# Unit rows by VectorE, upper parts by ScalarE, FFN results scaled by VectorE, and a PSUM bank per task in the last two iterations

## What was changed

The product into qk_unit goes from GpSimd to VectorE and the separate VectorE product into the upper parts goes away; ScalarE copies qk_unit into the upper parts instead. The FFN result goes from PSUM to SBUF by a VectorE multiplication with the scale, where ScalarE copied it and GpSimd multiplied; GpSimd still adds it. In iterations 8 and 9 the four banks of the scores join the ring as banks 3 to 6, TensorE's work is listed anew, and VectorE scales and adds the results of both last pairs.

```diff
-WARM = (14, 14)
+WARM = (14, 14, 6, 5)
...
+    RING, NBANK = 3, 7
+    LAST_BANK_OF = ({"out0": 2, "ffn2": 1, "ffn3": 3, "ffn4": 0, "ffn5": 4, "turn2": 2, "y0": 5, "y1": 6, "ffn0": 1, "ffn1": 3},
+                    {"ffn2": 0, "ffn3": 4, "ffn4": 2, "ffn5": 1, "y0": 3, "y1": 0})
...
+        bank += [score_ps[i][:, 4 * half:4 * half + 4, :].rearrange("p h n -> p (h n)") for i in range(2) for half in range(2)]
...
@@ GpSimd, add_y; its qk_norm and both calls of it are removed @@
-                nc.gpsimd.tensor_tensor(y_sb[:, e, :], y_sb[:, e, :], down_scale[:], ALU.mult).then_inc(y_scaled, 1)
-                pool.wait_ge(y_scaled, done + 1)
                 nc.gpsimd.tensor_tensor(tile_of(done), tile_of(done), y_sb[:, e, :], ALU.add).then_inc(result_ready, 1)
...
@@ ScalarE; drain_y is removed @@
+            def qk_hi(p, e):
...
+                act.wait_ge(unit_ready, b + 3)
+                if since(b, -1):
+                    act.wait_ge(stacked, 32 * (b + 2))
+                nc.scalar.copy(qk_parts[:, :, 0, :], qk_unit[:]).then_inc(qk_hi_ready, 1)
...
                 exp_octet(p, 1, 0)
+                if not (isinstance(p, int) and p == FIRST):
+                    qk_hi(p, 0)
                 tanh_chunk(p, 2, 5)
...
                 context_hi(p + 1, 0)
+                if isinstance(p, int) and p == PAIRS:
+                    turn2_hi(p)
                 upper(p, 2, 5)
...
-                drain_y(p, 1)
                 tanh_chunk(p, 1, 0)
+                qk_hi(p, 1)
                 tanh_chunk(p, 1, 1)
...
@@ VectorE; qk_upper becomes qk_norm @@
-                nc.vector.tensor_tensor(qk_parts[:, :, 0, :], qk_raw[:], root_y[:, 0:2 * H].unsqueeze(2).to_broadcast([P, 2 * H, HD]),
-                                        ALU.mult).then_inc(qk_hi_ready, 1)
+                    dve.wait_ge(qk_lo_ready, b + 2)
+                nc.vector.tensor_tensor(qk_unit[:], qk_raw[:], root_y[:, 0:2 * H].unsqueeze(2).to_broadcast([P, 2 * H, HD]),
+                                        ALU.mult).then_inc(unit_ready, 1)
...
+            def scale_y(p, e):
...
+                dve.wait_ge(filled[k], m)
+                dve.wait_ge(result_ready, done + 1)
+                nc.vector.tensor_tensor(y_sb[:, e, :], bank[k][:, 0:D], down_scale[:], ALU.mult).then_inc(drained[k], 1)
...
                 if isinstance(p, int) and p == PAIRS:
                     up(p, 2, 2)
-                    roots(p, 0, 1, 2)
+                    roots(p, 0, 1, 7)
+                    normalize2(p, 0)
                     gate(p, 2, 3)
-                    roots(p, 0, 3, 3)
                     up(p, 2, 3)
-                    roots(p, 0, 4, 7)
-                    normalize2(p, 0)
                     gate(p, 2, 4)
                     up(p, 2, 4)
+                    turn2_lo(p)
...
-                    roots(p, 1, 5, 7)
+                    roots(p, 1, 5, 6)
+                    scale_y(p, 0)
+                    roots(p, 1, 7, 7)
                 normalize2(p, 1)
+                qk_norm(p, 1)
+                scale_y(p, 1)
                 normalize(p, 1)
-
                 weight_pieces(p, 1, 0)
-                qk_upper(p, 1)
...
@@ TensorE; iterations 8 and 9 become one list, down_part does the chunks given for both tiles @@
+            def last_pairs(wide_weights):
+
+                p = PAIRS
+                weigh(p, 0, 0)
+                out_rows(p, 0)
+                for j in (2, 3, 4, 5):
+                    chunk(p, j, wide_weights)
+                down_part(p, (0, 1, 2), wide_weights)
+                keep_warm(WARM[2])
+                turn2(p)
+                keep_warm(WARM[3])
+                chunk(p, 0, wide_weights)
+                down_part(p, (3, 4), wide_weights)
+                chunk(p, 1, wide_weights)
+                down_part(p, (5,), wide_weights)
+                for j in (2, 3, 4, 5):
+                    chunk(p + 1, j, wide_weights)
+                down_part(p + 1, (0, 1, 2, 3), wide_weights)
+                down_part(p + 1, (4,), wide_weights)
+                down_part(p + 1, (5,), wide_weights)
```

More of the change, by code:

```diff
@@ L132, in build_program, with bank_of @@
     TASKS = list(BANK_OF)
-    NBANK = 3
+    RING, NBANK = 3, 7
+    LAST_BANK_OF = ({"out0": 2, "ffn2": 1, "ffn3": 3, "ffn4": 0, "ffn5": 4, "turn2": 2, "y0": 5, "y1": 6, "ffn0": 1, "ffn1": 3},
+                    {"ffn2": 0, "ffn3": 4, "ffn4": 2, "ffn5": 1, "y0": 3, "y1": 0})
+    def bank_of(p, task):
+        if isinstance(p, int) and p >= PAIRS:
+            return LAST_BANK_OF[p - PAIRS].get(task, BANK_OF[task])
+        return BANK_OF[task]
     def exists(p, task):
@@ L146, in use @@
     def use(p, task):
-        pos, in_bank = TASKS.index(task), BANK_OF[task]
+        pos, in_bank = TASKS.index(task), bank_of(p, task)
         q = p if isinstance(p, int) else FIRST_STEADY
         n = sum(exists(i, other) for i in range(FIRST, q + 1) for k, other in enumerate(TASKS)
-                if BANK_OF[other] == in_bank and (i < q or k <= pos))
+                if bank_of(i, other) == in_bank and (i < q or k <= pos))
         each = list(BANK_OF.values()).count(in_bank)
@@ L233, in build_program @@
         pv_ps = stack.enter_context(nc.psum_tensor("pv_ps", [P, 512], F32))
-        bank = [stack.enter_context(nc.psum_tensor(f"bank{i}", [P, 512], F32)) for i in range(NBANK)]
+        bank = [stack.enter_context(nc.psum_tensor(f"bank{i}", [P, 512], F32)) for i in range(RING)]
+        bank += [score_ps[i][:, 4 * half:4 * half + 4, :].rearrange("p h n -> p (h n)") for i in range(2) for half in range(2)]
         w_loaded = [sem(f"w_loaded{i}") for i in range(3)]
@@ L301, in build_program @@
         h_lo_ready = sem("h_lo_ready")
-        y_scaled = sem("y_scaled")
         last_y_scaled = sem("last_y_scaled")
@@ L509, in add_y @@
             def add_y(p, e):
-                if isinstance(p, int) and p == PAIRS + 1:
+                if isinstance(p, int) and p >= PAIRS:
                     return
@@ L540, in iteration @@
                 context_lo(p, 1)
-                qk_norm(p, 0)
                 split_chunks(p, 2, (2,))
@@ L549, in iteration @@
                 context_lo(p + 1, 0)
-                qk_norm(p, 1)
                 split_qk(p, 1)
@@ L656, in copy_qk @@
                         act.wait_ge(unit_ready, b + 2)
-                        act.wait_ge(qk_hi_ready, b + 2)
                     nc.scalar.copy(qk_raw[:].rearrange("p h d -> p (h d)"), bank[k][:]).then_inc(drained[k], 1)
-            def drain_y(p, e):
-                task = f"y{e}"
-                if not here(p, task):
+            def qk_hi(p, e):
+                b = 2 * p + e
+                if not has_tile(p, b + 2) or isinstance(b, int) and b == -2:
                     return
[L665 to L671, removed]
+                act.wait_ge(unit_ready, b + 3)
+                if since(b, -1):
+                    act.wait_ge(stacked, 32 * (b + 2))
+                nc.scalar.copy(qk_parts[:, :, 0, :], qk_unit[:]).then_inc(qk_hi_ready, 1)
             def tanh_chunk(p, q, j):
@@ L781, in iteration @@
                     power_ffn(2)
-                turn2_hi(p)
-                drain_y(p, 0)
+                if not (isinstance(p, int) and p == PAIRS):
+                    turn2_hi(p)
                 exp_octet(p, 1, 3)
-                drain_y(p, 1)
                 tanh_chunk(p, 1, 0)
+                qk_hi(p, 1)
                 tanh_chunk(p, 1, 1)
@@ L943, in sum_squares, with qk_norm @@
                                             ALU.add).then_inc(sums_ready, 1)
-            def qk_upper(p, e):
+            def qk_norm(p, e):
                 b = 2 * p + e
@@ L953, in qk_upper @@
                 if since(b, -1):
-                    dve.wait_ge(stacked, 32 * (b + 2))
-                nc.vector.tensor_tensor(qk_parts[:, :, 0, :], qk_raw[:], root_y[:, 0:2 * H].unsqueeze(2).to_broadcast([P, 2 * H, HD]),
-                                        ALU.mult).then_inc(qk_hi_ready, 1)
+                    dve.wait_ge(qk_lo_ready, b + 2)
+                nc.vector.tensor_tensor(qk_unit[:], qk_raw[:], root_y[:, 0:2 * H].unsqueeze(2).to_broadcast([P, 2 * H, HD]),
+                                        ALU.mult).then_inc(unit_ready, 1)
             def qk_double(p, e):
@@ L1053, in turn2_lo, with add_last_pairs @@
                                         ALU.subtract).then_inc(drained[k], 1)
[L1055 to L1064, removed]
+            def scale_y(p, e):
+                task = f"y{e}"
+                if not here(p, task) or isinstance(p, int) and p >= PAIRS:
+                    return
+                k, m = use(p, task)
+                done = 2 * (p - 2) + e
+                dve.wait_ge(filled[k], m)
+                dve.wait_ge(result_ready, done + 1)
+                nc.vector.tensor_tensor(y_sb[:, e, :], bank[k][:, 0:D], down_scale[:], ALU.mult).then_inc(drained[k], 1)
+            def add_last_pairs():
```

(50 more changed lines are left out.)

## The computation

```python
q = rmsnorm((layernorm(x) @ Wq.T) by head);  k = rmsnorm((ctx @ Wk.T) by head);  v = ctx @ Wv.T
x = x + tanh(g_xattn) * softmax(q k^T / sqrt(8)) v
n = layernorm(x)
h = silu(n @ Wgate.T) * (n @ Wup.T)          # 704 columns, six chunks of at most 128
x = x + tanh(g_ffn) * (h @ Wdown.T)          # W = (int - 128) * scale of the row
```

## The kernel as it stood

| what | value |
|---|---|
| median of three runs | 254.87 us |
| profiled execution, its time | 252.63 us |
| profiled execution, its span | 250.4 us |
| mean granted TensorE clock | 0.923 |
| busy: TensorE, VectorE, ScalarE, GpSimd | 209.6, 193.1, 165.0, 121.9 us |
| TensorE busy from 145 to 160 us, and from 220 to 235 us | 14.78 and 9.37 of 15 us |
| granted clock from 145 to 160 us, and from 220 to 235 us | 1.00 and 0.80 |

### Profiler output for the unedited kernel

How to read it: one execution, slowest core, us unless ns; L and a number is a source line. 1 busy time by engine, 2 the same in 40 slices (tenths; PEclk the granted TensorE clock), 3 DMA queues, 4 the chain that set the end, 5 groups by cost and what they waited for, 6 DMA issues and landing times.

```text
span 250.4 us, 7077 instructions
## 1 busy us (share of the span) xinstructions
PE 209.6 (84%) x2536; PEld 171.3 (68%) x2536; DVE 193.1 (77%) x574; ACT 165.0 (66%) x311; POOL 121.9 (49%) x160
## 2 busy tenths in 40 slices
PE   7694875688399899979997999799998998982973
PEld 7592753466178687849885888588777876862963
DVE  4799499798976989696959795969698977686163
ACT  4458599466258886785588768755987588553260
POOL 6211343423424645755484649462946473644442
PEclk9996599589779999997999999979999999997699
DMA  5999405040807040604050405040623150000001
GB/s 168 286 395 339 94 3 85 5 82 7 86 3 86 1 86 1 130 3 84 3 127 0 83 0 126 0 83 1 63 65 67 19 116 16 23 23 0 21 22 45
DMA packets 39692, 17.82 MB, mean 71 GB/s; under 512 B 32752, under 2 KB 39024, under 8 KB 39536
## 3 DMA queue, kind: packets, MB, share of 16 engines
q1 hardware_dynamic: 39664, 17.45, 31.3%
HBM read 7.48 MB, written 2.10 MB: 38 GB/s over the span
## 4 chain that ended last, share of the span: by engine, by line
DVE 36%; PE 27%; issue 17%; POOL 8%; ACT 6%; DMA 2%; SPq 2%; DVEq 1%; POOLq 0%; ACTq 0%
PE bank L1326 8%; PE pv_ps L1294 5%; PE bank L1421 4%; PE bank L1392 4%; DVE sums L942 4%; DVE hidden L1034 3%; DVE qk_parts L955 3%; DVE silu L1018 3%; POOL y_sb L516 2%; DMA w_raw<-w_qkv_dram 2%; POOL x_all L507 2%; PE bank L1362 2%; PE score_ps L1275 2%; DVE root_y L811 2%; DVE root_y L903 2%
## 5 line engine op out<-in xcount | busy, mean ns | idle before, releaser
L594 ACT ACTIVATE probs<-score_ps 128x1024 f32<-128x1024 f32 x64 | 66.1, 1035 | 5.8 <-PE score_ps L1275 5.8
L1294 PE MATMUL pv_ps<-probs,v_blocks 128*32 128x128 f32 x1024 | 43.3, 287 | 8.8 <-ACT probs L594 5.9
L1392 PE MATMUL bank<-x_hi,gu_hi 128*128 128x256 f32 x176 | 46.8, 301 | 2.0 <-DVE hidden L1034 2.0
L530 POOL TENSOR_TENSOR qk_unit<-qk_raw,root_y 128x512 f32<-128x512 f32 x15 | 17.4, 1158 | 57.7 <-DVE root_y L815 57.7
L1392 PE MATMUL bank<-x_lo,gu_hi 128*128 128x256 f32 x176 | 44.0, 285 | 0.0
L488 POOL TENSOR_TENSOR h_lo<-hidden,h_hi 128x256 fp32r<-128x256 f32 x40 | 31.3, 794 | 15.9 <-ACT h_hi L697 15.9
L1392 PEld LDWEIGHTS bank<-x_hi,gu_hi 128*128 128x128 f32 x176 | 34.3, 195 | 6.1 <-issue 2.6
L1294 PEld LDWEIGHTS pv_ps<-probs,v_blocks 128*32 128x32 f32 x1024 | 25.0, 112 | 16.3 <-ACT probs L594 9.1
L1326 PE MATMUL bank<-w_hi,xc_hi 128*128 128x256 f32 x96 | 31.7, 330 | 3.5 <-POOL w_lo L559 1.8
L1392 PEld LDWEIGHTS bank<-x_lo,gu_hi 128*128 128x128 f32 x176 | 34.3, 195 | 0.0
L686 ACT ACTIVATE tanh_g<-bank,half_gate 128x256 f32<-128x256 f32 (+1 forms) x48 | 22.7, 472 | 17.3 <-PE bank L1392 15.5
(11 more groups left out here) (105 smaller groups left out, 440.6 us busy)
## 6 DMA issues: line engine op xcount, KB each, us to landing
out_dram<-x_all SPq DMA_DIRECT2D x16, 128.0 KB, 2.0
gu_int<-w_gu_dram SPq DMA_DIRECT2D x1, 1536.0 KB, 8.8
x_all<-x_dram SPq DMA_DIRECT2D x1, 1280.0 KB, 14.4
ctx_sb<-ctx_dram SPq DMA_DIRECT2D x1, 1280.0 KB, 17.5
w_raw<-w_qkv_dram SPq DMA_DIRECT2D x3, 256.0 KB, 3.3
dn_int<-w_dn_dram SPq DMA_DIRECT2D x1, 768.0 KB, 10.1
x_all<-x_dram SPq DMA_DIRECT2D x2, 256.0 KB, 5.3
ctx_sb<-ctx_dram SPq DMA_DIRECT2D x1, 512.0 KB, 6.5
```

The lines of the kernel that those rows point to most:

```text
L594: nc.scalar.activation(probs[:, t % 2, :], score_ps[t % 2][:].rearrange("p h n -> p (h n)"), ACT.Exp, scale=float(HD) ** 0.5 / UNIT ** 2). ...
L1294: last = nc.tensor.matmul(pv_ps[BLOCK * quadrant:BLOCK * (quadrant + 1), region * P:(region + 1) * P], v_blocks[:, e, h * BLOCK:(h + 1) * ...
L1392: last = nc.tensor.matmul(bank[k][:, a * TOK:(a + 1) * TOK], w[:, j, a, c, :], xx[:, c, :], start=(n == 1), stop=(n == (4 if wide_weights ...
```

## Expected

In the middle TensorE is close to full, its idle time hanging on a VectorE chain; in the tail it waits for buffers. 254.9 - 2.5 (middle) - 5 (tail) = 247.4 us, range 243.5 to 251.8.

## Timing with the edit

Run time went down by 3.8%.

The kernel after takes 244.62 us (243.53 to 245.82, four runs) where the kernel before, on the same chip, took 254.38 (252.96 to 255.37). The ratio is 0.962, with a 95% interval from 0.955 to 0.969: 9.8 us faster.

The account below looks back on a forecast made before the run.

Parts of the forecast that it names:

- the middle: Iterations where TensorE is close to full, its idle time hanging on a VectorE chain: about seven gain 0.3 to 0.5 us each, 2.5 us.
- the tail: The end, where TensorE waits for buffers: own banks, ungated root steps and split down products gain 5 us.
- VectorE held up by GpSimd: Middle: during GpSimd's unit rows x1n takes 1.36 us, undisturbed 0.48, delaying the hidden chunk that frees a bank.
- The scalings: Middle: GpSimd loses two scalings of 0.74 us ahead of the attention add; VectorE gets two of about 0.4 us.
- the first chunk of the last pair: Tail: would start near 230.7 instead of 235.64, 5 us sooner, with x1n about 1 and x_lo about 1.5 us sooner.
- the 11 warming products: Tail: counted, with more work on VectorE, against the gain; no size of their own given.
- The way to slower: ScalarE's copies and VectorE's scalings delay tanh and gates, 1 us in each of seven iterations: 256.5 us; chance of slower 0.08.

Follow-up runs that it names:

- the moves between engines alone: The kernel after with banks, order and final additions of iterations 8 and 9 as before, without the 11 warming products: 248.32 us, ratio 0.979.
- the tail alone: The kernel before with the new banks, order, warming products and final additions of iterations 8 and 9: 249.74 us, ratio 0.985.

## Review

### Why the prediction was right, and which term was too small

**The outcome and its main cause.** The forecast was 7.5 us, 2.5 in the middle and 5 in the tail; the kernel became 9.8 us faster, 254.4 to 244.6, by two gains that are independent: the moves between engines alone gave 5.6 us, the new list and banks of the last two iterations alone 4.2. Of the moves, one matters: GpSimd no longer multiplies the unit rows at the moment when VectorE normalizes a tile. With a product of the same shape put back on GpSimd at that moment, whose result nothing uses, the kernel took 253.9 us, as long as before, though the new tail was still there. That the loss is more than the 5.6 us fits the product's length, 1.36 us against 1.16 for the unit rows, and that the unit rows now stand on VectorE behind the held operation.

**VectorE held up by GpSimd.** The forecast read from the trace that the tile's normalization for the FFN takes 1.36 us while GpSimd multiplies and 0.48 otherwise, and that the next hidden chunk of the FFN, whose VectorE step frees a PSUM bank, is late for it. That was right, and incomplete: for the second tile of a pair the next normalization, that of x for the attention, was held instead (1.31 us). After the change the sixteen normalizations for the FFN take 8.2 us, before 15.5, with the spare product 20.3. Twelve operations that GpSimd's unit rows held before, and twelve that the spare product held, lasted 1.19 to 1.62 us, and every one ended 0.27 to 0.29 us after GpSimd's. The Trainium skill, page "SBUF — State Buffer", section "SBUF: two separate sides", says that VectorE, with two inputs in SBUF, and GpSimd, where it reads SBUF, share a port pair by an exclusive lock, so that the loser blocks for the whole instruction; the traces agree, by these 0.27 to 0.29 us. How much of the lost time is the held VectorE and how much GpSimd's own time isn't shown to the last microsecond. But from 100 to 205 us TensorE waits for no GpSimd result in any of these kernels, and its waits for VectorE's hidden chunks are 6.1 us before, 2.7 after and 5.3 with the spare product.

**The middle's size was the mis-sized term.** The forecast gave it 0.3 to 0.5 us in each of seven iterations, 2.5 us in all; the moves alone measured 5.6. It discounted the shorter operation because the statistics that follow wait for other things almost as long. But the held operation is itself on the way to the bank: the three pairs of tiles in the loop went from 25.81 to 24.13 us on average, 1.7 us each. Nor was the gain spread over seven iterations: the pair ahead of these three took 24.70 us before and 24.71 after, and those behind them gained 0.4. Of the 1.7 us, about 0.7 is TensorE's clock, which the forecast didn't price in the middle at all. In the kernel before, TensorE waits 1.84 us of four for banks in a pair, and in two of the three pairs its clock then falls to 1.2 GHz, which makes the 18 products of queries, keys and values take 3.85 us in place of 2.38. In the kernels with the middle as before, pairs with such a fall took 26.1 to 26.3 us, pairs without 24.9 to 25.3. Warming products (of the identity, whose result nothing uses) put into TensorE's waits for banks held the clock at 2.4 GHz and brought the loop to 25.15 us a pair; the other 1.0 us a pair goes with the moves.

**The scalings.** The forecast named GpSimd's two scalings ahead of the attention add as a second source, since they stood in the chain of waits. With the scaling put back to ScalarE and GpSimd the kernel took 244.4 us, the same as after, though VectorE's statistics then waited 18.2 us in all for the attention add and not 12.9. So a wait on the chain can be filled by another that ends as late; which one does here wasn't read from the traces.

**The tail.** The forecast was 5 us; alone it measured 4.2, and 5.3 in the two traces. The parts came near what was worked out, in part by luck: from the last copy of weighted values, the normalization starts 0.9 us sooner (forecast 1), the lower part x_lo of its transpose 1.9 (forecast 1.5), and the first chunk of the last pair 4.9 (forecast 5; 10.93 us after that copy, not 15.78). The chunk waits for x_lo, which before ended at 232.56, so with x_lo only 1.5 us sooner it could not have begun near 230.7, as forecast, but at 231.1 at the earliest. What the forecast counted only as a burden, the 11 warming products, is part of the gain: without them TensorE's clock fell to 0.58 of full in the four microseconds after the wait for x_lo, and the stretch from the last copy of weighted values to the end took 26.7 us instead of 25.2.

**The way to slower.** That ScalarE's copies and VectorE's scalings, in order ahead of the tanh and the gates, would cost 1 us an iteration, did not come about in the loop. (Its time was added up wrongly too: 254.9 - 5 + 7 is 256.9 us, not 256.5.) At the start something like it may have: to the fifth of the sixteen copies of weighted values the four kernels with the moves and no spare product needed 85.3 to 88.1 us, the three without the moves 82.5 to 84.7. From the first to the third copy the four took 23.0 to 23.5 us and the three 22.0 to 22.9, so about 1 us of it may be theirs. The rest lies where the runs differ without them: the first copy comes at 33.2 to 35.5 us, and TensorE's gaps at the branch behind the third copy add up to between 2.5 and 6.7. So this stays open.

### What to carry to other kernels

When a VectorE operation lasts several times its usual length, look at what GpSimd started at the same instant: the pair of rows names the cause, and a spare GpSimd operation put back in its place tests it in one run. A duplicate product on GpSimd is not free work beside VectorE, even if its engine idles half the time, as it did here (121.9 us busy of 250.4). Price a wait of TensorE with the clock that follows it, and before moving an operation for its place in the chain of waits, ask what would end last without it; here the scaling was in the chain before, and in the kernel after its place was worth nothing.

### What the runs showed of the hardware that was not expected

Right behind the branch on the width of the weights TensorE stands still twice, with nothing to wait for in the profile but issue: 4.6 us in all in the trace before, 6.7 after, 5.4 with the moves alone, 5.9 with the tail alone, 5.2 to 6.5 in the kernel after with the warming products of the tail left out, the spare product or the scaling put back, and a single 2.5 us in the kernel before with the warming products. The traces of before and after differ by 6.4 us; with equal gaps at the branch it would be some 2.0 more. The Trainium skill, page "Runtime: NRT & Kernel Launch", section "Instruction fetch mechanics", says that a taken branch to a target outside the window already loaded stalls the engine for a fetch; the gaps lie where the branch does, but no run here changed the branch alone.

When GpSimd and VectorE are released by the same root step, it is not always the same one that is held. In the kernel before, GpSimd's product started at 134.29 and x1n, at 134.30, was held; at 146.52 x1n ran its 0.48 us, GpSimd's product started at 146.72, and the next VectorE operation, xn, was held. Nor does the earlier start in the trace decide: at 44.61 x1n started 0.04 us ahead of the product and was held all the same, 1.40 us. And the unit rows aren't the only GpSimd work that holds VectorE: in the kernel after, where they are gone, one x1n still takes 0.99 us and ends 0.28 us after an addition on GpSimd.

```profile
44.61 1.40 DVE L915 SCALAR_TENSOR_TENSOR x1n<-x_all,x_mean_var,root_y 128x256 f32<-128x256 f32 x1
44.65 1.07 POOL L530 TENSOR_TENSOR qk_unit<-qk_raw,root_y 128x512 f32<-128x512 f32 x1 [4.20 <-DVE root_y L815]
```

```profile
216.07 0.74 POOL L526 TENSOR_TENSOR x_all<-x_all,y_sb 128x256 f32<-128x256 f32 x1 [2.80 <-DVE y_sb L1057]
216.10 0.99 DVE L908 SCALAR_TENSOR_TENSOR x1n<-x_all,x_mean_var,root_y 128x256 f32<-128x256 f32 x1
```
